# Plain fp32 weights and a plain fp32 PV product in place of split fp32r pairs

**Profiler page.** How to read it: one execution, slowest core, us unless ns; L and a number is a source line. 1 busy time by engine, 2 the same in 40 slices (tenths; PEclk the granted TensorE clock), 3 DMA queues, 4 the chain that set the end, 5 groups by cost and what they waited for, 6 DMA issues and landing times.

```text
span 237.8 us, 2730 instructions; the slowest of 8 cores (236.1 to 237.8 us)
## 1 busy us (share of the span) xinstructions
PE 189.8 (80%) x912; PEld 153.0 (64%) x912; DVE 189.1 (80%) x310; ACT 118.9 (50%) x224; POOL 100.6 (42%) x90
## 2 busy tenths in 40 slices
PE   0684667948999891999899949579968879998994
PEld 0432547826878570787787737458647668896994
DVE  1599966575279999959993999999999999788452
ACT  2016158752587956058638917635914353425330
POOL 0127685160484899412403971911454940410000
PEclk9998575995999998599999999999997979999999
DMA  4981040220000013004300043340000000000000
GB/s 99 279 281 40 20 156 4 88 67 21 0 0 3 1 49 127 0 0 121 113 13 1 0 134 112 101 141 0 3 0 0 0 0 0 3 1 0 3 22 22
DMA packets 4701, 12.04 MB, mean 51 GB/s; under 512 B 848, under 2 KB 2384, under 8 KB 4688
## 3 DMA queue, kind: packets, MB, share of 16 engines
q1 hardware_dynamic: 4688, 11.88, 16.2%
HBM read 11.61 MB, written 0.26 MB: 50 GB/s over the span
## 4 chain that ended last, share of the span: by engine, by line
DVE 52%; PE 23%; issue 9%; POOL 8%; ACT 4%; DMA 3%; SPq 0%; POOLq 0%; DVEq 0%
DVE plo L885 15%; DVE psums L898 9%; PE pS L1025 6%; PE pO L1080 4%; DVE acc L747 4%; PE pS L1059 3%; PE pO L1040 3%; DVE stats L610 3%; DMA x_own<-in_x 3%; DVE root_t L647 3%; POOL root_y L359 2%; POOL pool_t L366 2%; DVE z L671 1%; DVE qT L685 1%; ACT q_squares L509 1%
## 5 line engine op out<-in xcount | busy, mean ns | idle before, releaser
L885 DVE TENSOR_TENSOR plo<-p,phi 128x1024 fp32r<-128x1024 f32 x32 | 55.0, 1721 | 9.8 <-ACT p L539 9.4
L1059 PE MATMUL pS<-qT,kT 128*128 128x512 f32 x192 | 54.1, 421 | 2.2 <-DVE kT L685 1.3
L1059 PEld LDWEIGHTS pS<-qT,kT 128*128 128x128 f32 x192 | 37.0, 202 | 11.0 <-DVE kT L685 1.5
L1080 PE MATMUL pO<-phi,v 128*128 128x512 f32 x128 | 37.7, 418 | 5.5 <-DVE oT L889 5.5
L535 ACT ACTIVATE phi<-pS 128x1024 fp32r<-128x1024 f32 x32 | 33.4, 1043 | 14.6 <-PE pS L1059 14.6
L1080 PEld LDWEIGHTS pO<-phi,v 128*128 128x128 f32 x128 | 25.7, 203 | 12.4 <-issue 6.2
L539 ACT ACTIVATE p<-pS 128x1024 f32<-128x1024 f32 x32 | 33.4, 1043 | 0.0
L898 DVE TENSOR_TENSOR psums<-psums,p 128x1024 f32<-128x1024 f32 x17 | 28.9, 1700 | 0.0
L359 POOL TENSOR_TENSOR root_y<-root_v,pool_c 128x1 f32<-128x1 f32 (+2 forms) x10 | 10.2, 1026 | 38.7 <-DVE root_v L640 38.7
L401 POOL TENSOR_TENSOR psums<-psums,p 128x1024 f32<-128x1024 f32 x7 | 18.7, 2677 | 13.1 <-ACT p L539 9.1
L1080 PE MATMUL pO<-plo,v 128*128 128x512 f32 x64 | 21.4, 417 | 3.4 <-DVE plo L885 3.3
(11 more groups left out here) (195 smaller groups left out, 329.9 us busy)
## 6 DMA issues: line engine op xcount, KB each, us to landing
raw<-in_w SPq DMA_DIRECT2D x4, 704.0 KB, 4.2
raw<-in_wq SPq DMA_DIRECT2D x4, 512.0 KB, 6.6
raw<-in_wout SPq DMA_DIRECT2D x4, 512.0 KB, 3.3
wmod_sb<-in_wmod SPq DMA_DIRECT2D x3, 512.0 KB, 8.2
x_rest<-in_x SPq DMA_DIRECT2D x3, 256.0 KB, 7.7
raw<-in_w SPq DMA_DIRECT2D x1, 768.0 KB, 4.4
raw<-in_w SPq DMA_DIRECT2D x1, 640.0 KB, 3.9
x_own<-in_x SPq DMA_DIRECT2D x1, 256.0 KB, 6.4
```

The costliest lines, as they stand in the source:

```text
L885: nc.vector.tensor_tensor(plo[:, t % 2, :], p32[:, t % 3, :], phi[:, t % 3, :], ALU.subtract).then_inc(plo_ready, 1)
L1059: mm = pe.matmul(pS[t % 2][:, c, :], kT[:, a, j * P:(j + 1) * P], qT[:, g % 2, m, c * BANK:(c + 1) * BANK], start=(s == 0), stop=(s == 2))
L1080: mm = pe.matmul(pO[:, c, :], v[:, a, j, :], moving[:, c * BANK:(c + 1) * BANK], start=(j == 0 and s == 0), stop=(j == KT - 1 and s == 2))
```

**Timings so far.**

| | before |
|---|---|
| time, median of 3 | 239.94 us |
| span of the profiled execution (slowest core, core 5) | 237.8 us |
| spans of the cores | 236.1 to 237.8 us |
| PE (TensorE matmul) busy | 189.8 us, 80% |
| PEld (weight loads, beside PE) busy | 153.0 us |
| DVE (VectorE) busy | 189.1 us, 80% |
| ACT (ScalarE) busy | 118.9 us |
| POOL (GpSimd) busy | 100.6 us |
| mean granted TensorE clock, die 0 / die 1 | 0.906 / 0.901 |
| the chain that ended last | DVE 52%, PE 23%, issue 9%, POOL 8% |

**Task.**

```python
xn = layernorm(x) * (1 + ca) + sa             # then a second layernorm * g_norm, [2, 1024, 256]
q, kv = xn @ Wq, xn @ Wkv                     # 16 heads of 128; one key and value head
k, v = kv[..., :128], kv[..., 128:]
q, k = l2norm(q * 16) * 4, l2norm(k) * 4
attn = softmax(q @ k.T)                       # 1,024 keys
x = x + ga * layernorm((attn @ v) @ Wout) * g_out
h = layernorm(x) * (1 + cb) + sb
logits = h @ router_w.T                       # 8 experts, the best 2 kept
x = x + gb * sum over the 2 of softmax weight * (silu(h @ w1_gate) * (h @ w1_up)) @ w2
```

**Modification.** All weights are loaded once into buffers of their own and used as plain fp32; the same holds for the transposed activations `xT`, `hT`, `aT` and `oT`, for `v` and for the exponentials. One exponential per score tile remains, in four buffers; `phi`, `plo`, every split of a weight and every low part except those of `qT` and `kT` are gone. Only the scores stay in three fp32r passes. Modulation of the second half of the rows moves from GpSimd to VectorE, and so do GpSimd's seven additions to the sums. The loads of `wq` and `wout` no longer wait for buffers; those of `w1` and `w2` wait for the early tiles they overlay.

```diff
-                nc.scalar.activation(phi[:, t % 3, :].rearrange("p (c n) -> p c n", c=CH), src, ACT.Exp, scale=16.0).then_inc(phi_ready, 1)
-                if t >= 3:
-
-                    act_e.wait_ge(psum_added, added(t - 3))
-                nc.scalar.activation(p32[:, t % 3, :].rearrange("p (c n) -> p c n", c=CH), src, ACT.Exp, scale=16.0).then_inc(p32_ready, 1)
...
+                if t >= 4:
+
+                    act_e.wait_ge(pv_done, t - 3)
+                    act_e.wait_ge(psum_added, added(t - 4))
+                nc.scalar.activation(p32[:, t % 4, :].rearrange("p (c n) -> p c n", c=CH), src, ACT.Exp, scale=16.0).then_inc(p32_ready, 1)
...
-                nc.vector.tensor_tensor(plo[:, t % 2, :], p32[:, t % 3, :], phi[:, t % 3, :], ALU.subtract).then_inc(plo_ready, 1)
...
-                if j and t not in POOL_ADDS:
+                if j:
...
-                for s, (a, m) in enumerate(((HI, HI), (LO, HI), (HI, LO))):
-                    if m == LO:
-                        pe.wait_ge(plo_ready, t + 1)
-                    moving = phi[:, t % 3, :] if m == HI else plo[:, t % 2, :]
-                    for c in range(CH):
-                        if g and j == 0 and s == 0:
-
-                            pe.wait_ge(o_lo_ready, CH * (g - 1) + c + 1)
-                        mm = pe.matmul(pO[:, c, :], v[:, a, j, :], moving[:, c * BANK:(c + 1) * BANK],
-                                       start=(j == 0 and s == 0), stop=(j == KT - 1 and s == 2))
+                for c in range(CH):
+                    if g and j == 0:
+
+                        pe.wait_ge(o_ready, CH * (g - 1) + c + 1)
+                    mm = pe.matmul(pO[:, c, :], v[:, j, :], p32[:, t % 4, c * BANK:(c + 1) * BANK], start=(j == 0), stop=(j == KT - 1))
...
-                        for s, (a, m) in enumerate(PASSES):
-                            mm = pe.matmul(place(job), xT[:, a, k, t * P:(t + 1) * P], wq_sb[:, m, quarter, k, :],
-                                           start=(s == 0 and k == 0), stop=(s == 2 and k == KC - 1))
+                        mm = pe.matmul(place(job), xT[:, k, t * P:(t + 1) * P], wq_sb[:, quarter, k, :], start=(k == 0), stop=(k == KC - 1))
...
-                        for s, (a, m) in enumerate(PASSES):
-                            mm = pe.matmul(pS[n % 2][:, e, 0:2 * INNER], hT[:, t, a, k, :], w1_sb[:, m, i, k, e, :],
-                                           start=(s == 0 and k == 0), stop=(s == 2 and k == KC - 1))
+                        mm = pe.matmul(pS[n % 2][:, e, 0:2 * INNER], hT[:, t, k, :], w1_sb[:, i, k, e, :], start=(k == 0), stop=(k == KC - 1))
...
-            for n in range(2, len(PIECES)):
-
-                sp.wait_ge(piece_lo, n - 1)
-                load_piece(n)
...
+            for i in (2, 3):
+                sp.dma_start(wq_sb[:, i, :, :].rearrange("p k f -> p (k f)"), wq[i, :, :]).then_inc(dma_wq[i], 16)
+            for i in range(4):
+                sp.dma_start(wout_sb[:, 4 * i:4 * i + 4, :].rearrange("p h f -> p (h f)"), wout[i, :, :]).then_inc(dma_wout[i], 16)
+
+            for job in ("xt3", "kt3", "mod1", "mod2"):
+                sp.wait_ge(ready(job), nth(job))
+            for i in range(4):
+                sp.dma_start(w1_sb[:, i, :, :, :].rearrange("p k e f -> p (k e f)"), w1[i, :, :]).then_inc(dma_w1[i], 16)
+            sp.dma_start(w2_sb[:, :, :].rearrange("p r f -> p (r f)"), w2).then_inc(dma_w2, 16)
```

More of the change, by code:

```diff
@@ L64 @@
     BANK_JOBS.setdefault(_bank, []).append(_job)
-HALVED = ("xt", "kv", "kt", "qp", "qt", "ht", "at")
+HALVED = ("kv", "kt", "qp", "qt")
 BANK_OF = {job: bank for bank, jobs in BANK_JOBS.items() for job in jobs}
@@ L162, in block_program @@
         qn = sb("qn", [P, GH, DH])
[L163 to L166, removed]
+        router_sb = sb("router_sb", [P, KC, E])
+        hT = sb("hT", [P, TILES, KC, P])
+        wkv_sb = sb("wkv_sb", [P, KC, 2 * DH])
         logits = sb("logits", [P, E])
@@ L176, in block_program @@
         route = sb("route", [P, TILES, E])
[L179 to L190, removed]
+        qT = sb("qT", [P, 2, 2, COLS], F32R)
+        kT = sb("kT", [P, 2, N], F32R)
+        v = sb("v", [P, KT, DH])
+        p32 = sb("p32", [P, 4, COLS])
+        wout_sb = sb("wout_sb", [P, HEADS, D])
+        oT = sb("oT", [P, COLS])
+        queries = ExitStack()
+        wq_sb = sb("wq_sb", [P, 4, KC, BANK], F32, queries)
+        xT = sb("xT", [P, KC, N], F32, queries)
+        queries.close()
+        late = ExitStack()
+        act = sb("act", [P, TILES, ROWS], F32, late)
+        aT = sb("aT", [P, RT, P], F32, late)
+        o_sb = sb("o_sb", [P, TILES, D], F32, late)
+        sb("to_xT_end", [P, 4 * KC * BANK + KC * N - TILES * ROWS - RT * P - TILES * D], F32, late)
+        silu = sb("silu", [P, 2, 2, INNER], F32, late)
         early = ExitStack()
-        before = 4 * 2 * KC * BANK + 2 * KC * N + 2 * N + 4 * COLS + 2 * N + 8 * COLS
-        sb("kept_beside_early", [P, before], F32, early)
         x_rest = sb("x_rest", [P, KT - TILES, D], F32, early)
@@ L198, in block_program @@
         wmod_sb = sb("wmod_sb", [P, 3, KC, BANK], F32, early)
-        sb("to_wout_end", [P, 2 * HEADS * D - (KT - TILES) * D - KT * D - KT * DH - 3 * KC * BANK], F32, early)
-        wkv_raw = sb("wkv_raw", [P, KC, 2 * DH], F32, early)
-        wkv_sb = sb("wkv_sb", [P, 2, KC, 2 * DH], F32R, early)
         early.close()
[L204 to L212, removed]
+        w1_sb = sb("w1_sb", [P, 4, KC, 2, 2 * INNER], F32, late)
+        w2_sb = sb("w2_sb", [P, RT, D], F32, late)
         late.close()
@@ L242, in block_program @@
         dma_mod = [sem(f"dma_mod{c}") for c in range(3)]
-        raw_in = [sem(f"raw_in{i}") for i in range(2)]
+        dma_wq = [sem(f"dma_wq{i}") for i in range(4)]
+        dma_wout = [sem(f"dma_wout{i}") for i in range(4)]
+        dma_w1 = [sem(f"dma_w1{i}") for i in range(4)]
+        dma_w2 = sem("dma_w2")
         (cond_exp, silu_ready, constants, dve_chain, root_in, root_out, root_done, pool_chain, pool_root) = map(sem, (
             "cond_exp silu_ready constants dve_chain root_in root_out root_done pool_chain pool_root").split())
[L246 to L251, removed]
+        (z_normed, v_ready) = map(sem, "z_normed v_ready".split())
+        (scores_ready, p32_ready, psum_added, pv_done, o_ready) = map(sem, (
+            "scores_ready p32_ready psum_added pv_done o_ready").split())
+        (z_end_ready, top_ready, exp_ready, route_ready) = map(sem, (
+            "z_end_ready top_ready exp_ready route_ready").split())
         (up_ready, silu_done, gated, down_done, out_ready) = map(sem, "up_ready silu_done gated down_done out_ready".split())
@@ L281, in root_of @@
             return pool_r[:, POOL_ROOTS.index(name), 0:root_width(name)]
[L283 to L293, removed]
         def x_tiles(p):
@@ L301, in _ @@
         def _(sp):
[L302 to L310, removed]
             def load_x(p):
@@ L375, in query_norm @@
                 inverse_root(q_ss[:, c, :], f"q{g}{c}")
[L377 to L412, removed]
+            for name in ("a0", "b0", "a1", "b1", "k0"):
+                power(name)
             query_norm(0, 0)
             query_norm(0, 1)
-            split_lo(2)
@@ L416, in _ @@
             power("k1")
[L417 to L421, removed]
-            split_lo(4)
-            split_lo(5)
-            query_norm(2, 0)
-            query_norm(2, 1)
-            split_lo(6)
-            split_lo(7)
-            query_norm(3, 0)
-            query_norm(3, 1)
-            split_lo(8)
-            split_lo(9)
-            split_lo(10)
-            split_lo(11)
-            power("c0")
@@ L435, in _ @@
-            power("d0")
-            split_lo(12)
-            for t in POOL_ADDS[3:]:
-                add_step(t)
-            split_lo(13)
-            power("c1")
-            power("d1")
+            for g in range(1, GROUPS):
+                query_norm(g, 0)
+                query_norm(g, 1)
+            for name in ("c0", "d0", "c1", "d1"):
+                power(name)
         @block.scalar
@@ L457, in normalise @@
                 ins.then_inc(z_normed, 1)
-            def split_hi(n):
-                src, (hi, _) = split_views(n)
-                act_e.wait_ge(raw_in[n % 2], 16 * (n // 2 + 1))
-                if n == 4:
-                    for job in ("xt3", "kt3", "mod1", "mod2"):
-                        act_e.wait_ge(ready(job), nth(job))
-                if n == 8:
-                    for job in ("qp30", "qp31"):
-                        act_e.wait_ge(ready(job), nth(job))
-                if n >= 12:
-                    act_e.wait_ge(scores_ready, STEPS - KT if n == 12 else STEPS)
-                nc.scalar.copy(hi, src).then_inc(piece_hi, 1)
             def high_part(job, dst):
@@ L478, in high_part, with whole @@
                 nc.scalar.copy(dst, place(job)[:, 0:dst.shape[-1]]).then_inc(half(job), 1)
+            def whole(job, dst):
```

(106 more changed lines are left out.)

59 lines of the change are left out of this document (17 added, 42 removed).

**Outcome.** Run time went down by 8.6%.

The changed kernel takes 219.36 us (median of four, 219.09 to 219.37) against 239.86 us for the old one on the same chip: the ratio is 0.9141, with a 95% interval of 0.9127 to 0.9155. The profiled execution has a span of 217.6 us on its slowest core, again core 5. Some executions of old and new kernels in the later series had a die at a lower clock and took longer; every later time is the median of the others.

A forecast was written before the change was run, and what follows sets the result against it. TensorE was to replace VectorE as the loop's limit. 240 - 9 (loop) - 4 (ahead) + 3.5 (behind) gave about 230 us, a full-clock count about 222; it took 225, 8 in 10 between 214 and 235.

The forecast's parts named there:

- That VectorE held the old loop, and that TensorE would take its place: Attention loop: VectorE sets the pace before the change; TensorE, busy 124.8 of 146.4 us, becomes the limit after it.
- the 55 us of `plo` work: Attention loop: the change takes 55.0 us of `plo` subtractions off VectorE.
- That removing `plo` is what frees the loop: Attention loop: VectorE, pacing it with `plo` subtractions and `psums` additions at 1.7 us each, loses 55.0 us of `plo`.
- The price of plain fp32: TensorE products: PV goes from 1.36 to 1.71 us per step, an expert tile from 1.92 to about 2.35 us.
- The loop: Attention loop: 138 us of TensorE work, about 5 back from clock, about 4 of waits: 137 us instead of 146.4.
- A second count: Counted from work at full clock: 128 us in the loop, about 222 us in all.
- the two totals, 230 and 222: Whole kernel: about 230 us from the summed terms, about 222 us counted from work at full clock.
- Ahead of the loop: Before the loop: the weight split, the low parts and the contention with GpSimd go, saving 4 us.
- The end: Behind the loop, bound by TensorE: expert tiles add 3.5 us, down products add 2, vanished `hT` and `aT` subtractions return 2.
- The way to the other side: Loop: TensorE's 21.6 us of waits stay or the clock falls, 18 us of work added: about 254 us; slower: 0.07.

**Why the prediction was right on the side and too cautious on the size.**

The forecast was 225 us (214 to 235), the measured time 219.36. Of the 20.2 us between the two profiled spans (237.8 and 217.6), the loop gives 18.5 (146.4 to 127.9 us), the stretch ahead of it 5.65, and the end takes 4.0 back.

**That VectorE held the old loop, and that TensorE would take its place: right.** After the change TensorE is busy in all 127.88 us of the loop and makes 81% of the chain, VectorE 10%.

**The main cause: GpSimd's long subtractions stretched VectorE's operations while VectorE was the limit.** With the 14 weight subtractions (13 on GpSimd, one on VectorE) replaced by plain copies on ScalarE in the old kernel (which leaves the low parts' subtraction out), the loop fell from 146.4 to 127.1 us and the time to 218.7 us, as good as the changed kernel; VectorE's busy time in the loop fell by 22.1 us for 142 operations in both. In the other direction, 14 subtractions on GpSimd that nobody waited for, in a kernel with plain weights and split PV (three fp32r passes with `phi` and `plo`), raised the time from 219.3 to 251.1 us and VectorE's busy time by 31.8 us; in the changed kernel, where VectorE has slack, the same 14 cost 0.8 us. The prediction named the contention, but counted it only ahead of the loop; in the loop it put the gain down to the 55 us of `plo` work.

**That removing `plo` is what frees the loop: only half right.** Plain PV alone brought 15.0 us (225.2 us) and plain weights alone 21.0 us (219.3 us), against 240.2; both together give no more than the weights alone. They are two ways out of the same overload. With the weights plain, going on to plain PV gave nothing that can be measured (219.25 and 219.36 us): it costs TensorE 11.5 us and saves 3.3 us of idle time and 7.5 us of busy time, of which some 5 us (an estimate from the granted clock by stretch) were lost to a lower clock.

**The price of plain fp32: right.** PV was put at 1.71 us per step and measured 1.72; an expert tile was put at 2.35 us and measured 2.37; a plain 128x512 record lasts 599 ns in the mean. The size taken for one such record in a row, 0.43 us, is what 1.72 us for four gives. It was picked between 0.40 and 0.47 us; the upper bound does not follow from the slow 1,061 ns records: taken for records at half clock, they give (1,061 - 190) / 2, about 0.44 us, by estimate.

**The loop: the mis-sized term, 137 us forecast, 127.9 measured.** It started from 124.8 us of TensorE busy time, added 13 for the dearer products, took 5 off for a steady clock and put 4 on for remaining waits. The 4 us of waits did not appear: TensorE is never idle in the loop. The clock gave back about 9 us and not 5, an estimate from the granted clock of the loops (7% of 146.4 us lost before, 1% of 127.9 after). Those two make 8 of the 9 us; the last one would be tails of records ahead of waits, which count as busy. A second count in the same prediction, from work at full clock, said 128 us; it gave no working, so that its hitting the mark confirms little. The forecast of 225 was chosen between the two totals, 230 and 222.

**Ahead of the loop: 4 us forecast, 5.65 measured**, with the same sign. VectorE took over GpSimd's modulation, and its operations on a tile last 0.48 us each, where four of the old, simpler ones took 3.28 us beside GpSimd; the statistics that follow start at 24.3 us in place of 28.1. With only the weight subtractions gone from the old kernel this stretch fell from 54.3 to 52.7 us, so most of the 5.65 us has another source; which, no run separates. **The end: 3.5 us forecast, 4.0 measured.** TensorE's busy time there rose by 4.9 us (32.6 to 37.5): the dearer expert and down products are paid nearly in full.

**The way to the other side did not come**: it had TensorE's 21.6 us of waits in the loop stay, or the clock fall, for about 254 us. The waits went with VectorE's overload, and the granted clock in the loop rose from 0.93 to 0.99.

**What to carry to other kernels.**

Before moving a long two-input operation to GpSimd to unload VectorE, compare one VectorE operation's minimum with its mean: here `plo` had 1.22 us at the least and 1.72 in the mean, and taking the subtractions off GpSimd shortened the loop by 19 us. Where VectorE is the limit such work is better removed or put elsewhere (the same number of copies on ScalarE left the old kernel 21 us faster, though three of the added copies, 3.1 us, stood in the loop's chain); where VectorE had slack, it cost 0.8 us. Exchanging three fp32r passes for plain fp32 costs TensorE about a quarter more (1.72 against 1.36 us), and paid here only because the split's side work sat on the limiting engine: with that work out of the way it gave nothing. Sum TensorE's future time from the durations of unbroken runs in the chain (1.37 + 1.72 + 0.86 us for a step here), not from its busy time in a stretch with waits and a granted clock of 0.93.

**What the runs showed of the hardware.**

A VectorE operation can be held until the GpSimd operation beside it ends, whatever its own size: a 128x1 operation whose line has a median of 0.16 us lasted 3.15 us, to 185.15 us, where the GpSimd subtraction ended at 185.13; a 128x256 `tensor_scalar` of 0.29 us lasted 2.48 us. `acc`, which reads one operand from PSUM, stayed at 0.48 us in the mean in every run, also where two of them ran beside a long subtraction.

That contention cost two thirds of the time that GpSimd was busy: 47.5 us of subtractions that nobody waited for cost 31.9 us of kernel time, with a granted clock in the loop of 0.87 in place of 0.95.

Small waits may cost more by the clock than by themselves: in the kernel with plain weights and split PV, 3.3 us of idle TensorE in the loop came with some 5 us more lost to the clock (an estimate) than in the changed kernel, where TensorE was never idle and the clock fell only at the loop's start. That the waits brought it down is not shown: it fell just at 92 and 124 us and not at other waits, as the one before 151.3 us.
